# Residual convolution moved into the first group's iteration, and three products with more columns

### What is the reference?

```python
x = x + conv3x3(group_norm(x))                       # (32, 16, 16, 128), float32
t = tokens(x)                                        # 32 images x 256 tokens x 128
def attention(nx, t):                                # nx = layer_norm(t) * g + b
    q, k, v = heads(nx @ w_qkv)                      # 8 heads of 16; q scaled
    q_l, k_l = means of q, k over 4 tokens           # 64 landmarks
    attn1, attn2, attn3 = softmax(q k_l'), softmax(q_l k_l'), softmax(q_l k')
    z = attn2.T / (max row sum * max column sum)     # maxima over the whole batch
    for _ in range(6):
        az = attn2 @ z
        z = 0.25 * z @ (13 I - az @ (15 I - az @ (7 I - az)))
    out = attn1 @ z @ (attn3 @ v)
    out = out + conv_along_tokens(v, res_kernel)     # 33 taps, one kernel for each head
    return merge(out) @ w_out + b_out
t = t + (attention's result + omega * its input)
t = t + network(layer_norm(t))                       # decoding, 7 small layers, one-hot
```

### Which lines change?

The residual convolution leaves the end of stage one, and only the scale stays there. In stage two, slots 1 to 24 of the first body take it up, three slots for a head: the two diagonal blocks in a slot each, then both off-diagonal blocks as tiles of 32 rows (the band reaches 16 tokens over the edge). The first similarity product and the addition of the residual wait for its last copies. The Toeplitz matrix stays in SBUF for stage two. Apart from that, three products stream more columns: z W 80 instead of 16, attention by W 102 instead of 34 (the operand repeated three times, the surplus overwritten by the next product), and the network's results 128 instead of 32.

```diff
@@ -145,6 +145,7 @@
         cs_all = sb("cs_all", [P, NU])
         gmx = sb("gmx", [P, 8])
         rc = sb("rc", [P, 2])
+        toep = sb("toep", [P, HEADS, 2, TOK])
 
 
         actx = ctx.enter_context(ExitStack())
@@ -162,7 +163,6 @@
         qkb = sb("qkb", [P, 2], actx)
         vb = sb("vb", [P, C], actx)
         taps = sb("taps", [P, KS * KS, CONV_F], actx)
-        toep = sb("toep", [P, HEADS, 2, TOK], actx)
         xs = sb("xs", [P, 2, UT, C], actx)
         xs2 = sb("xs2", [P, 2, UT, C], actx)
         ytmp = sb("ytmp", [P, UT, C], actx)
@@ -615,16 +615,6 @@
                     if conv_:
                         conv_by_token(u + 2, par)
 
-                def residual(h):
-
-                    for a in range(2):
-                        if h >= 2:
-                            eng.wait_ge(s_resd[a], h - 1)
-                        for b in range(2):
-                            ins = eng.matmul(res_bank(h, a)[:, :], toep[:, h, b, a * P:(a + 1) * P],
-                                             v_by_image[:, :, b, h * D:(h + 1) * D], start=(b == 0), stop=(b == 1))
-                        ins.then_inc(s_res, 1)
-
                 def scale():
 
                     eng.wait_ge(s_gx, 1)
@@ -634,13 +624,8 @@
                     eng.matmul(bank[1][:, 0:1], ones[0:1, :], gmx[0:1, 5:6], start=True, stop=True).then_inc(s_gp, 1)
 
                 steps(eng, run)
-                eng.wait_ge(s_toep, 16 * HEADS)
-                since(eng, s_vall, NU - 1)
                 since(eng, s_wd, NU - 1)
-                for h in range(HEADS):
-                    residual(h)
-                    if h == 5:
-                        scale()
+                scale()
 
             @block.vector
             def _(eng):
@@ -798,11 +783,6 @@
                     if conv_:
                         add_t(u + 2, par)
 
-                def copy_residual(h):
-                    eng.wait_ge(s_res, 2 * h + 2)
-                    eng.tensor_copy(v_by_image[:, :, 1, h * D:(h + 1) * D],
-                                    res_bank(h, 1)[:, :].rearrange("p (i d) -> p i d", d=D)).then_inc(s_resd[1], 1)
-
                 def scale():
                     eng.wait_ge(s_wd, NU)
                     eng.tensor_reduce(gmx[:, 0:1], rs_all[:, :, :], AX.XY, ALU.max)
@@ -827,10 +807,7 @@
                 eng.tensor_copy(hcol[:, 0:2], hind[:, :]).then_inc(s_hp, 1)
                 eng.wait_ge(s_hp, 3)
                 steps(eng, run)
-                for h in range(HEADS):
-                    copy_residual(h)
-                    if h == 3:
-                        scale()
+                scale()
 
             @block.scalar
             def _(eng):
@@ -918,11 +895,6 @@
                         copy_attn3(u, 1)
 
                 steps(eng, run)
-                for h in range(HEADS):
-                    eng.wait_ge(s_res, 2 * h + 2)
-                    eng.activation(v_by_image[:, :, 0, h * D:(h + 1) * D],
-                                   res_bank(h, 0)[:, :].rearrange("p (i d) -> p i d", d=D), ACT.Copy)\
-                       .then_inc(s_resd[0], 1)
 
             @block.gpsimd
             def _(eng):
@@ -1087,6 +1059,7 @@
         pair_bank = [(*ps_f, *ps_a), (*ps_a, *ps_f)]
         ps_w = [(ps_f[0], ps_a[0]), (ps_a[0], ps_a[1])]
         ps_o, ps_pr = (ps_a[0], ps_a[0]), (ps_a[0], ps_a[1])
+        RESIDUAL = 1
         head_rows = [slice(hh * LM, (hh + 1) * LM) for hh in range(2)]
         own, cross = slice(0, PAIRS), slice(PAIRS, PU)
 
@@ -1201,8 +1174,8 @@
                     for i in range(PU):
                         for r in head_rows:
                             c0 = i % PAIRS * WIDE
-                            ins = eng.matmul(ps_p[2 * un + i // PAIRS][r, c0 + LM:c0 + SG], a_cur[r, un, i, :],
-                                             st[r, un, i, LM:SG], start=True, stop=True, skip_group_check=True)
+                            ins = eng.matmul(ps_p[2 * un + i // PAIRS][r, c0:c0 + SG], a_cur[r, un, i, :],
+                                             st[r, un, i, :], start=True, stop=True, skip_group_check=True)
                     ins.then_inc(s_zw[un], 1)
 
                 def transpose_a(body, un):
@@ -1246,8 +1219,26 @@
                     if k and phase >= 2:
                         second_product(body, k, un)
 
+                def residual(h, part):
+
+                    if part < 2:
+                        if h >= 2:
+                            eng.wait_ge(s_resd[part], h - 1)
+                        eng.matmul(res_bank(h, part)[:, :], toep[:, h, part, part * P:(part + 1) * P],
+                                   v_by_image[:, :, part, h * D:(h + 1) * D], start=True, stop=False,
+                                   skip_group_check=True)
+                        return
+                    for a, r in ((0, slice(0, 2 * D)), (1, slice(P - 2 * D, P))):
+                        ins = eng.matmul(res_bank(h, a)[:, :], toep[r, h, 1 - a, a * P:(a + 1) * P],
+                                         v_by_image[r, :, 1 - a, h * D:(h + 1) * D], start=False, stop=True,
+                                         skip_group_check=True)
+                    ins.then_inc(s_res, 1)
+
                 def sim1(g, un, half):
 
+                    if un == 0 and half == 0 and g == 0:
+                        eng.wait_ge(s_resd[0], HEADS)
+                        eng.wait_ge(s_resd[1], HEADS)
                     if half == 0:
                         eng.wait_ge(s_ql2[un], g * 16 + 16)
                         eng.wait_ge(s_kb[un], g + 1)
@@ -1282,9 +1273,12 @@
                     for t in range(2):
                         for p in range(PAIRS):
                             c0 = (t * PAIRS + p) * LM
-                            ins = eng.matmul(ps_w[un][j][:, c0:c0 + 2 * D + 2],
+                            copies = 1 if (t, p) == (1, PAIRS - 1) else 3
+                            cols = wblk.shape[3]
+                            ins = eng.matmul(ps_w[un][j][:, c0:c0 + copies * cols].rearrange("p (o c) -> p o c", c=cols),
                                              e1t[:, p, (2 * j + t) * P:(2 * j + t + 1) * P],
-                                             wblk[:, un, j * PAIRS + p, :], start=True, stop=True,
+                                             wblk[:, un, j * PAIRS + p, :].rearrange("p (o c) -> p o c", o=1)
+                                             .broadcast_to([P, copies, cols]), start=True, stop=True,
                                              skip_group_check=True)
                     ins.then_inc(s_o[un], 1)
 
@@ -1331,8 +1325,8 @@
                         eng.wait_ge(s_hc[un], (LAYERS - 1) * (g + 1))
                         for t in range(UT):
                             c0 = (un * UT + t) * 2 * D
-                            ins = eng.matmul(ps_f[0][:, c0:c0 + 2 * D], src[:, un, t * P:(t + 1) * P],
-                                             fwl[:, :].rearrange("p (o i) -> p o i", o=1).broadcast_to([P, D, 2]),
+                            ins = eng.matmul(ps_f[0][:, c0:c0 + P], src[:, un, t * P:(t + 1) * P],
+                                             fwl[:, :].rearrange("p (o i) -> p o i", o=1).broadcast_to([P, LM, 2]),
                                              start=True, stop=True, skip_group_check=True)
                     ins.then_inc(s_hl, 1)
 
@@ -1365,8 +1359,11 @@
                 def body(b):
                     for slot in range(SLOTS):
                         newton(b, slot)
+                        if b == 0 and 0 <= slot - RESIDUAL < 3 * HEADS:
+                            residual(*divmod(slot - RESIDUAL, 3))
                         output(b, slot)
 
+                eng.wait_ge(s_toep, 16 * HEADS)
                 bodies(eng, body)
 
             @block.scalar
@@ -1461,9 +1458,17 @@
                             if (g := due(body, slot, "exp", un, p)) is not None:
                                 exp1(g, un, p)
 
+                def copy_residual(h):
+                    eng.wait_ge(s_res, h + 1)
+                    eng.activation(v_by_image[:, :, 0, h * D:(h + 1) * D],
+                                   res_bank(h, 0)[:, :].rearrange("p (i d) -> p i d", d=D), ACT.Copy)\
+                       .then_inc(s_resd[0], 1)
+
                 def body(b):
                     for slot in range(SLOTS):
                         newton(b, slot)
+                        if b == 0 and (slot - RESIDUAL) % 3 == 2 and 0 <= slot - RESIDUAL < 3 * HEADS:
+                            copy_residual((slot - RESIDUAL) // 3)
                         output(b, slot)
 
                 bodies(eng, body)
@@ -1653,9 +1658,16 @@
                             if (g := due(body, slot, "sub", un, p)) is not None:
                                 less_max(g, un, p)
 
+                def copy_residual(h):
+                    eng.wait_ge(s_res, h + 1)
+                    eng.tensor_copy(v_by_image[:, :, 1, h * D:(h + 1) * D],
```

(7 more changed lines are left out.)

### Where does the old version spend its time?

How to read it: one execution, slowest core, us unless ns; L and a number is a source line. 1 busy time by engine, 2 the same in 40 slices (tenths; PEclk the granted TensorE clock), 3 DMA queues, 4 the chain that set the end, 5 groups by cost and what they waited for, 6 DMA issues and landing times. The chain is left out here.

```text
span 952.4 us, 30932 instructions
## 1 busy us (share of the span) xinstructions
PE 788.7 (83%) x12618; PEld 584.8 (61%) x12618; DVE 592.8 (62%) x2065; ACT 481.3 (51%) x1353; POOL 369.8 (39%) x781
## 2 busy tenths in 40 slices
PE   3279999999997986685997998997988998988746
PEld 2146666666655536575776777866867867767432
DVE  3057878787877224556767757756766578676320
ACT  1037777777776214443546355364464465552503
POOL 1035454645453003324534444435443445444230
PEclk9689999999999797877988879798797699897757
DMA  4421212121211003112122122122122122221000
GB/s 136 114 80 57 79 51 84 47 80 56 66 37 45 12 20 90 45 52 55 28 61 53 49 71 65 51 52 66 38 56 63 45 55 57 47 55 32 23 1 22
DMA packets 58949, 52.28 MB, mean 55 GB/s; under 512 B 9144, under 2 KB 50616, under 8 KB 58808
## 3 DMA queue, kind: packets, MB, share of 16 engines
q1 hardware_dynamic: 58808, 50.31, 18.7%
HBM read 19.62 MB, written 15.21 MB: 37 GB/s over the span
## 5 line engine op out<-in xcount | busy, mean ns | idle before, releaser
L1188 PE MATMUL quad<-dt,s 64*64 64x80 f32 x3072 | 93.6, 270 | 15.5 <-DVE dt L1512 10.6
L1675 POOL TENSOR_TENSOR et<-st,less 128x64 f32<-128x64 f32 x96 | 30.7, 320 | 188.0 <-DMA sx<-st 187.6
L1188 PEld LDWEIGHTS quad<-dt,s 64*64 64x64 f32 x3072 | 80.6, 163 | 35.7 <-issue 33.8
L1188 PE MATMUL quad<-st 64*64 64x80 f32 x3072 | 81.3, 249 | 10.2 <-DVE st L1525 5.8
L1188 PEld LDWEIGHTS quad<-st 64*64 64x64 f32 x3072 | 69.7, 146 | 25.0 <-issue 22.1
L491 PE MATMUL bank<-pad,wconv 64*64 64x256 f32 x1152 | 79.8, 400 | 3.3 <-ACT xc L840 3.2
L1274 PE MATMUL bank<-ident,e 128*128 128x128 f32 x256 | 49.9, 336 | 36.5 <-ACT e L1421 36.4
L1285 PE MATMUL bank<-wblk,e1t 128*128 128x34 f32 x512 | 76.4, 315 | 1.4 <-ACT e1t L1429 1.4
L1285 PEld LDWEIGHTS bank<-wblk,e1t 128*128 128x128 f32 x512 | 73.5, 231 | 4.2 <-ACT e1t L1429 2.2
L1511 DVE SCALAR_TENSOR_TENSOR dt<-sx,quad 128x256 f32<-128x256 f32 x96 | 40.2, 419 | 54.1 <-DMA sx<-st 48.6
L1390 ACT ACTIVATE s<-quad 128x256 f32<-128x256 f32 x96 | 36.9, 385 | 59.2 <-PE quad L1188 59.1
(11 more groups left out here) (212 smaller groups left out, 1872.6 us busy)
## 6 DMA issues: line engine op xcount, KB each, us to landing
sx<-st SPq DMA_DIRECT2D x192, 80.0 KB, 2.1
xs<-in_x SPq DMA_DIRECT2D x32, 256.0 KB, 3.4
q_dram<-qsb SPq DMA_DIRECT2D x16, 256.0 KB, 2.0
a_dram<-a_st SPq DMA_DIRECT2D x16, 256.0 KB, 3.3
b_a<-a_dram SPq DMA_DIRECT2D x16, 256.0 KB, 2.9
b_q<-q_dram SPq DMA_DIRECT2D x16, 256.0 KB, 3.3
out<-fin SPq DMA_DIRECT2D x8, 512.0 KB, 4.2
band<-toep SPq DMA_DIRECT2D x8, 288.0 KB, 3.4
```

The lines of the kernel that those rows point to most:

```text
L1188: ins = eng.matmul(ps_p[2 * un + crossed][c, cols(i)], lhs(r, crossed * PAIRS + i), rhs(r, crossed * PAIRS + i), start=True, stop=True, sk ...
```

### How fast was the old version?

| | |
|---|---|
| median of 3 runs | 954.67 us |
| the profiled execution | 954.1 us, its span 952.4 us |
| granted TensorE clock, mean | 0.863 |
| PE busy / weight loads busy | 788.7 us (83%) / 584.8 us (61%) |
| DVE / ACT / POOL busy | 592.8 / 481.3 / 369.8 us |
| scale chain between the residual's matmuls (L631 to L819) | 344.66 to 346.61 us |
| its two DVE reductions ahead of it (L808, L809) | 0.29 and 0.16 us |

### Faster or slower?

The edit saved 5.7% of the run time.

The changed kernel takes 899.56 us (median of four executions, 897.35 to 903.61) against 955.14 us before in the same comparison; the ratio is 0.943 with an interval of 0.938 to 0.948. The forecast was 915 us with a range of 890 to 938. The profiled execution took 898.32 us and its span is 896.6 us, 55.8 us shorter than the span of 952.4 us before.

What follows compares the result with a forecast made beforehand. TensorE was taken to bound both touched stretches: the residual standing alone, and a first-body chain with half of TensorE idle. 954.7 - 19 (residual moved) - 21 (clock kept by wider products) gave about 915 us, range 890 to 938.

Steps and rivals of the forecast that it cites:

- both mechanisms: Residual convolution moved from stage one's end into the first body, 19 us net; wider products keeping the clock up, 21 us.
- the residual's new place: Residual convolution moved into the first body: stage one ends about 28.7 us earlier, 10 us given back, net gain 19 us.
- the wider products: Seven later bodies: fuller streaming of TensorE may keep its clock up at about equal pass cost; 21 us gained.
- 3 us in each of seven bodies, 21 us: Clock gain counted per steady iteration, below the most possible, since dips may move and DVE and ACT chains take some.
- 4 to 5 us as the most: Upper limit of time each steady iteration gets back if fuller streaming keeps the clock up.
- 28.7 us saved at the end of stage one, 10 us given back: Only a 3 us scale chain stays at stage one's end; the first body's six rounds grow by 10 us.
- from 5.9 to about 7.5 us: First body's Newton round: a four-microsecond gap hides two added products; the others and the copies lengthen the round.
- not 20.6: Residual's matmuls in the first body: 0.86 us a product, 2.6 us a head, 20.6 us for eight heads.
- The rival, a product and a copy on each of 24 slots (961 us): First body: slots lengthen by 0.86 + 0.60 us, 35 us against 28.7 saved, no clock gain; chance of slower 0.05.
- under an "if": Off-diagonal blocks in the first body: if the two 32-row tiles run side by side, they cost one product per head.

Runs made afterwards that it cites:

- e1t: Not a run: a buffer in the profile rows, operand of the last group's 32-pass attention by W matmul (L1278), awaited from ACT (L1426).

### Why the time fell by more than was forecast

The forecast was 915 us (890 to 938), and 899.56 us were measured. The direction and both mechanisms held, and the time lay within the range. Two terms of the sum were mis-sized, both too cautious: 19 us for the residual's new place, where 23.0 us were measured, and 21 us for the wider products, where the seven bodies behind the first lost 30.1 us. Another 2.7 us lie ahead of these stretches and behind them.

**The main cause of the larger half: the clock.** Attention by W runs 32 passes in a row, with the weight loads beside them busy nearly all the time (3.96 of 4.00 us in a window over them in the changed kernel). With 34 columns, in the kernel before, the granted clock fell to 0.50 (1.2 GHz) inside these passes in six of the seven bodies, with TensorE busy all the time, and the work behind them ran at half speed for several microseconds. With 102 columns the clock stays at 1.00 through them in all seven. The gap ahead of them does not decide it, as it can be the same: with all three products narrow TensorE was busy for 2.63 of the 4 us before passes in which the clock then fell, and in the changed kernel for 2.54 of the 4 us before passes in which it stayed. The passes themselves cost no more: at the full clock 16 take 1.97 us with either width. With the residual moved and all three products narrow the kernel took 929.87 us; with only attention by W widened it took 901.36 us, 28.5 us less.

**The step that failed in size: 3 us in each of seven bodies, 21 us.** The seven bodies fell by 30.1 us, 4.3 us each on average. The forecast had named 4 to 5 us as the most and took about a third off, because falls of the clock might move elsewhere and the chains of DVE and ACT might take some. Little was taken: over the seven bodies PE's busy time fell by 36.3 us (403.28 to 366.98 us), and the time by 30.1 us. The falls of the clock that are left in these bodies each begin in or behind a window of 2 us in which TensorE was busy for less than 0.7 us. No one figure fits each body, though: they went from 7.4 us shorter to 2.4 us longer.

**Of the three widened products one shows in the kernel's time.** At the full clock z W with 80 columns takes 1.32 us instead of 1.11 for a unit, and the network's results with 128 columns 2.05 us instead of 1.97. With these two narrow again and attention by W wide, the kernel took 901.36 us against 899.56 us, no difference that the intervals of their ratios (0.931 to 0.948 and 0.938 to 0.948) show. The forecast spoke of the three products together but reckoned with attention by W alone, and the time bears that out. The clock shows one thing more. In the first of the seven bodies it stood at 0.50 to 0.53 for the 10 us that follow the first 2 us of z W in the three kernels with 16 columns (the one before, the one with all three products narrow and the one with attention by W alone widened), and at 1.00 in the changed kernel. From z W to attention by W it took 13.28 to 14.78 us there and 10.16 us in the changed kernel. So z W held the clock at that one place, and the 3 us that it brought there do not show in the total.

**The place of the residual: 28.7 us saved at the end of stage one, 10 us given back.** The saving was right: the stretch from the last W transposes to the first Newton transposes shrank by 29.2 us. The first body, in which the residual now runs, grew by 6.2 us, not 10. The forecast had let a round (one Newton step of both units) grow from 5.9 to about 7.5 us by delays of the chain and by the copies. In fact the round became one solid row of matmuls of 7.08 us, four slots of 1.77 us, and the copies on ACT and DVE ran under them without holding TensorE up. Two errors cancel in part here, which is luck: a piece of the residual takes 1.06 us from start to start and not 0.86, so at that rate 24 of them are 25.4 us and not 20.6, but more of it was hidden than was reckoned. TensorE bounds the body now: with the off-diagonal blocks over all 128 rows it took 6.4 us more.

**The rival, a product and a copy on each of 24 slots (961 us), failed in both prices.** The forecast's slowest case let each slot of the first body grow by 0.86 us of matmul and 0.60 us of copy. A slot in fact grew by 0.29 us, from 5.93 to 7.08 us in a round of four: TensorE was free for 2.58 of 5.93 us before, so most of the matmuls cost nothing, and once TensorE fills the round the copies add nothing to it.

The Trainium skill, TensorE: Matmul & The Clock Gate, section "LDWEIGHTS (loading the stationary operand)", puts a weight load at the number of its columns over 1.2 in ns, which gives an estimate of 107 ns for 128. The spacing of the passes comes close to it at the full clock: in attention by W the second 16 of 32 passes add 3.76 - 1.97 = 1.79 us, 112 ns each, with 34 and with 102 columns alike. A single load's record lasts 192 ns (median), so the loads overlap, and at the clock of 0.50 the 32 passes of the last group took 7.04 us, 220 ns each. That the passes wait for their loads is read from this and from their equal time at either width; no run shortened the loads. The same page, "What's actually happening", lets the clock follow how busy TensorE has been. This case agrees where the engine really idles (in the changed kernel it fell to 0.50 behind a stretch of 4.00 us in which PE was busy for 1.48), but not inside attention by W with 34 columns, where the profile counts PE as busy for 2.00 of 2.00 us and the clock still fell to 0.50. The measurement decides here: what kept the clock there was the width of the product.

### What carries over to other kernels?

Read the granted clock in short windows beside the busy time: a stretch in which TensorE looks full can still be the one that loses the clock, and the price is paid by what comes behind. Where a product waits for its weight loads, more columns into places that are overwritten anyway can cost no time (1.97 us for 16 passes with 34 or 102 columns), and whether they hold the clock is a cheap trial, product by product. Work that stands alone between two stages is best moved where TensorE waits for a chain; count its matmuls against TensorE's idle time there. Copies on other engines added nothing to the time here, as TensorE filled the round.

### What did the runs show of the hardware that was not expected?

The two 32-row tiles of the off-diagonal blocks, on different rows and into different banks, ran side by side in full, a thing that the forecast had put under an "if": four passes of 512 columns took 1.13 us, the same as the two passes of one diagonal block, and 1.98 us over all 128 rows. The Trainium skill, TensorE: Matmul & The Clock Gate, section "The mechanism", describes such overlap of tiles, and the trace agrees.

More columns kept the clock, but in the last group they did not bring it back. There TensorE waits for the outputs' chain, the clock was down before the product began, and the 32 passes with 102 columns took 7.04 us, as they did with 34. The timeline of PE in the changed kernel:

```profile
848.26 1.12 PE L1265 MATMUL bank<-ident,e 128*128 128x128 f32 x4 [1.21 <-ACT e L1418]
850.06 7.04 PE L1278 MATMUL bank<-wblk,e1t 128*128 128x102 f32 x32 [0.69 <-ACT e1t L1426]
```

Its windows there:

```profile
845.00:850.00 5.00, 1.77 (x8) 1.14 (x8) 1.97 (x3) 2.33 (x4) 0.00 (x0) 0.70 0.36 107
850.00:857.10 7.10, 7.04 (x32) 6.90 (x32) 0.68 (x2) 0.01 (x1) 0.00 (x0) 0.50 0.00 0
```
